# Reordering the routing tail of a fused attention and mixture-of-experts layer

## Chip, cores and metric

One core of one Trainium2 chip runs the whole layer as one launch. The metric is the device time of that launch in microseconds (us); lower is better. The number given is the median of several runs.

## What is computed

`B, T, D = 8, 128, 128`. A gated cross-attention, then a gated mixture-of-experts layer (MoE), all float32:

```python
x = x + tanh(g_xattn) * attn(layernorm(x), ctx, ctx)      # 16 heads of 8, causal
normed = layernorm2(x) * gamma + beta                     # on tanh-gated x
logits = normed @ router_w.T                              # 8 experts
gates  = softmax(top2(softmax(logits)))
out    = sum over the 2 chosen e: gate * swiglu_e(normed) # width 384
out    = out + swiglu_shared(normed)                      # width 128
x = x + tanh(g_ffn) * out
```

## The kernel before

Five instruction queues run side by side and meet at semaphores: TensorE (PE), VectorE (DVE), ScalarE (ACT), GpSimd (POOL) and SyncE (SP, which here only issues DMAs). Each works strictly in the written order, so the order below is part of the design. `b` counts batches (sequences), `n, m` tiles (`4n + m`), `i, c` the batch `i + c`, `w` the head sets of a pair of batches, `s = w % 4`.

**Attention** (`pair`, L966 on PE, L760 on DVE). Per batch four head sets: `scores` (L879), row maxima `negmax` (L621, DVE), `expo` (L479, ACT), transposes `weights_T` (L891), copy `p_out` (L487, ACT), `values` (L901) into bank `Ob` together with the denominators, then `weigh` (L627, DVE: reciprocal and product), `out_proj` (L914), `residual` (L635, DVE: new x and its variance). The queues work on several batches at once: in batch b's stretch, b-1 gets its residual and b-2 its normalisation (`rstd2`, `normed`, L375, L380, POOL), transpose `n_T` (L923), copy `n_out` (L617, DVE), `logits` (L931), top-2 (`top`, L650) and one-hot counts (`route`, L659); b-3 gets its `rank` (L935, PE) and its slots (`place`, L669). `keys` (L869) for b+2 follow in the bank `Qb`, which also holds logits of b-2; they wait through `routed(..., LG)` until those are copied. `v_route` counts the steps of `route`: LG (copy of the logits), MX, IX, OH, MB, CUM = 1 to 6.

**Routing.** Each token goes to two experts. `send` (L393, POOL) writes its two normalised rows by indirect DMA into `xg_d`, a DRAM buffer sorted by expert, with room for all tokens per expert. Rows are then processed in tiles of 128 of one expert; at most `TILES = 23`. The tile table says at which row of `xg_d` each tile starts (`rowi`) and which expert's down weights it takes (`goff`). It is made in two stages, `counts` (L699), `rows_table` (L710) and `take` (L724), tiny dependent DVE steps; `link` (L694) puts a semaphore wait behind each. Stage 0 is made from the first `BEHIND = 5` batches and gives `EARLY = 3` tiles that are certainly full; stage 1, from all eight, gives the rest.

**Experts.** Per tile: SP loads rows and gate/up weights (`load_tile`, L323, four buffers), PE transposes the rows (`tok_T`, L1016), ACT copies (`tok_out`), PE multiplies (`inner`, L1026, gate and up half), ACT applies SiLU (`gate_out`), DVE the product (`product`, L742), PE projects down (`down`, L1037, with the expert's offset that `load_offset` reads into a register, L1023), ACT copies (`rows_out`), POOL scatters (`scatter`) to `y_d`. The shared expert runs in halves of four batches (`shared_half`, `shared_down`, `shared_mul`, `shared_silu`, `shared_out`, `shared_add`).

**The tail** is an order written out by hand for each engine: PE from L1048, DVE from L783, ACT from L536, POOL from L422, SP from L333. It interleaves the end of attention, the last batches' routing, the three early tiles and the shared expert. Batch 7's normalisation is split: `rstd2` on POOL, `centred_last` and `normed_last` on DVE. Then tiles 3 to 22 run (`over_tiles`, L246: tiles 3 to 7, a loop over 8 to 15, the rest). At the end the rows of `y_d` come back, and `SUMMED` batches are added up on DVE (L839), `SCALED` ones on ACT and POOL.

In `over_tiles` PE's step is:

```python
if tile_in(n, m):
    if tile_in(n, m + 1):
        tok_T(n, m + 1)
    inner(n, m, 0)
    inner(n, m, 1)
if tile_in(n, m - 1) and not tile_is(n, m, EARLY):
    down(n, m - 1)
if tile_in(n, m) and m % 4 != 3:
    load_offset(n, m)
```

Of the kernel before, what the change touches and what calls it, by code (L numbers as in the profile page):

```python
# [18 lines left out]
SUMMED = (0, 2, 4, 5, 6, 7)  # L19
# [21 lines left out]
def gated_layer(nc, x_h, ctxT_h, vec_h, wsmall_h, wgu_h, wdn_h, const_h, out_h):  # L41
# [3 lines left out]
    with ctx:  # L45
# [62 lines left out]
        thr = sb("thr", [T, E, E])  # L108

        tots = sb("tots", [T, 2, E])  # L110
        over = sb("over", [T, E, E])
        nt = sb("nt", [T, 2, E])
        rem = sb("rem", [T, E])
        inc = sb("inc", [T, E])
        ts = sb("ts", [T, E])
# [4 lines left out]
        left = sb("left", [1, E - 1])  # L120
# [3 lines left out]
        eidf = sb("eidf", [1, TT])  # L124
        goff = sb("goff", [1, TT], i32)
# [50 lines left out]
        LG, MX, IX, OH, MB, CUM = 1, 2, 3, 4, 5, 6  # L176
# [9 lines left out]
        p_go, v_idle, v_zero = sem("p_go"), sem("v_idle"), sem("v_zero")  # L186
# [39 lines left out]

        def routed(eng, b, step):
            if b >= 0:
                eng.wait_ge(v_route, CUM * b + step)
# [47 lines left out]
        def _(sp):  # L277
# [45 lines left out]
            def load_tile(n, m):  # L323

                row = sp.value_load(rowi[0:1, bass.ds(4 * n + m, 1)])
                done(sp, pe_gT, n, m - 4)
                done(sp, v_si, n, m - 4)
                sp.dma_start(XG[:, m % 4, :], xg_d[bass.ds(row, T), :]).then_inc(gat[m % 4], 16)
                done(sp, pe_gu, n, m - 4)
                sp.dma_start(WG[:, m % 4, :], wgu_h[bass.ds((row >> (ROOM.bit_length() - 1)) << (D.bit_length() - 1), D), :])\  # L330
                  .then_inc(wgt[m % 4], 16)
# [22 lines left out]
        def _(pool):  # L354
# [38 lines left out]
            def send(b):  # L393

                pool.wait_ge(v_slot, b + 1)
                pool.wait_ge(st_f, 16 * (b + 2))
                if b == 0:
                    pool.wait_ge(v_idx, 1)
                if b == B - 1:
                    pool.wait_ge(v_n7, 2)  # L400
                for k in range(2):
                    pool.indirect_dma_start(xg_d, bass.IndirectOffsetOnAxis(sloti[:, b, k:k + 1], 0), nr[:, b, k, :], None,  # L402
                                            bounds_check=rows_end, oob_is_err=False)\
                        .then_inc(st_g if b < BEHIND else st_h, 16)
# [6 lines left out]
            def pair(i):  # L411
                for c in range(2):
                    if has(i, c + 2):
                        normalise(i, c + 2)
                    if has(i, c - 3):
                        send(i + c - 3)
# [5 lines left out]
            send(B - 3)  # L422
            rstd2(B - 2, 1)
            send(B - 2)
            send(B - 1)
# [36 lines left out]
        def _(act):  # L462
# [72 lines left out]

            shared_silu(0)  # L536
# [38 lines left out]
        def _(dve):  # L575
# [18 lines left out]
            def routing_constants():  # L594
# [3 lines left out]
                dve.scalar_tensor_tensor(thr[:, :, :], tiles.unsqueeze(2).to_broadcast((T, E, E)), float(ROOM // T),  # L598
                                         tiles.unsqueeze(1).to_broadcast((T, E, E)), ALU.mult, ALU.add).then_inc(v_const, 1)
                dve.scalar_tensor_tensor(nr[:, :, :, D].bitcast(i32).rearrange("p b k -> p k b"),  # L600
# [248 lines left out]
        def _(pe):  # L849
# [116 lines left out]
            def pair(i):  # L966
                for w in range(8):
# [3 lines left out]
                    if s == 0:  # L971
                        scores(i, c, (2, 3))
# [179 lines left out]
```

## Time and profile before

| what | value |
|---|---|
| median of 3 runs | 180.57 us (179.59 to 181.91) |
| the profiled execution | 181.02 us |
| its span, first to last instruction | 179.0 us |
| mean granted PE clock | 0.945 of full |
| PE busy | 147.3 us, 82% |
| DVE busy | 91.3 us, 51% |
| ACT busy | 85.1 us, 48% |
| POOL busy | 71.8 us, 40% |
| chain that ended last, by engine | PE 61%, DVE 12%, DMA 9%, issue 7%, POOL 5% |

The profile is one execution. Busy time counts an engine's own instructions; "issue" in the chain is time in which the engine waited for nothing that the profile shows. The granted clock is the share of full speed (2.4 GHz) that PE ran at; 0.50 is 1.2 GHz. Times in all rows count from the span's start.

### The profile page before, as it was taken

How to read it: one execution, taken by the hardware profiler on the slowest of the kernel's cores; microseconds unless marked ns; L12 is line 12 of the kernel's file. 1: busy time of each engine (PE TensorE's matmuls, PEld its weight loads, DVE VectorE, ACT ScalarE, POOL GpSimd, SP SyncE). 2: the span in 40 equal slices, each digit the busy share in tenths (PEclk: the TensorE clock that was granted, in tenths of full speed). 3: DMA queues.
4: the chain of work that ended last, by engine and by line, in shares of the span. 5: the costliest groups of instructions: out<-in, count | busy, mean ns of one | idle time of the engine just before them, and what ended most of it. 6: DMA issues, size and time to landing. Idle time of an engine off the chain costs nothing.

```text
span 179.0 us, 4292 instructions
## 1 busy us (share of the span) xinstructions
PE 147.3 (82%) x1341; PEld 106.4 (59%) x1356; DVE 91.3 (51%) x319; ACT 85.1 (48%) x259; POOL 71.8 (40%) x93
## 2 busy tenths in 40 slices
PE   7868798988979798899969789639999999998100
PEld 2423455545646564465547488439999999998100
DVE  0535346654848757485798587701332333332345
ACT  2002776755585665749771633222444444443430
POOL 4091000160471827436180836730373444444430
PEclk9999999999999999999996999975999999999955
DMA  6782650709739199401002811188658978841073
GB/s 173 203 127 68 69 122 10 127 4 139 115 95 152 36 157 211 62 0 33 2 18 48 273 35 33 63 245 276 170 188 203 280 251 242 231 149 34 0 236 117
DMA packets 24531, 22.37 MB, mean 125 GB/s; under 512 B 2095, under 2 KB 20788, under 8 KB 24512
## 3 DMA queue, kind: packets, MB, share of 16 engines
q1 hardware_dynamic: 22256, 19.06, 47.2%
q0 software_dynamic: 1248, 2.11, 3.5%
q10 hardware_dynamic: 1008, 0.96, 1.6%
q8 instruction: 11, 0.18, 0.5%
q14 instruction: 8, 0.07, 0.1%
HBM read 15.19 MB, written 7.38 MB: 126 GB/s over the span
## 4 chain that ended last, share of the span: by engine, by line
PE 61%; DVE 12%; DMA 9%; issue 7%; POOL 5%; ACT 3%; SPq 2%; POOLq 0%; DVEq 0%
PE bank L1034 16%; PE bank L888 9%; PE bank L1044 8%; PE bank L910 7%; PE bank L898 7%; PE bank L885 4%; DVE rec L630 3%; DMA X<-in_x 3%; DMA YG<-y_d 2%; PE bank L867 2%; POOL xg_d L402 2%; PE bank L872 2%; DMA XG<-xg_d 2%; PE bank L1019 2%; DMA xg_d<-nr,sloti 1%
## 5 line engine op out<-in xcount | busy, mean ns | idle before, releaser
L483 ACT ACTIVATE P<-bank,nm 128x128 f32<-128x128 f32 x128 | 36.8, 387 | 3.0 <-DVE nm L624 3.0
L1034 PE MATMUL bank<-gT,WG 128*128 128x128 f32 x276 | 37.6, 289 | 0.0
L1034 PEld LDWEIGHTS bank<-gT,WG 128*128 128x128 f32 x276 | 35.3, 204 | 0.1
L432 POOL DMA_INDIRECT y_d<-Y,sring x23 | 22.4, 972 | 30.4 <-issue 20.2
L624 DVE TENSOR_REDUCE nm<-bank 128x4 f32<-128x512 f32 x32 | 20.6, 685 | 20.2 <-PE bank L888 20.2
L490 ACT ACTIVATE PT<-bank 128x512 f32<-128x512 f32 x32 | 19.5, 609 | 16.5 <-PE bank L898 16.5
L746 DVE TENSOR_TENSOR gH<-gS,bank 128x384 f32<-128x384 f32 x23 | 12.7, 553 | 24.9 <-PE bank L1034 22.5
L378 POOL TENSOR_TENSOR r<-ve,mhalf 128x1 f32<-128x1 f32 x8 | 4.6, 572 | 49.1 <-DVE ve L647 49.1
L898 PE MATMUL bank<-cst,P 128*128 128x128 f32 x128 | 20.2, 282 | 0.4 <-ACT PT L490 0.2
L1044 PE MATMUL bank<-WD,gH 128*128 x138 | 19.5, 278 | 0.6 <-ACT Y L534 0.6
L402 POOL DMA_INDIRECT xg_d<-nr,sloti x16 | 16.4, 1028 | 7.6 <-DVE sloti L677 4.5
L1044 PEld LDWEIGHTS bank<-WD,gH 128*128 128x128 f32 x138 | 17.5, 193 | 1.5 <-issue 1.2
L888 PE MATMUL bank<-kz,qT 32*128 32x512 f32 x64 | 18.0, 640 | 0.0
L534 ACT ACTIVATE Y<-bank 128x128 f32<-128x128 f32 x23 | 6.4, 278 | 21.7 <-PE bank L1044 21.7
L898 PEld LDWEIGHTS bank<-cst,P 128*128 128x128 f32 x128 | 15.4, 149 | 1.6 <-issue 1.0
L529 ACT ACTIVATE gS<-bank 128x384 f32<-128x384 f32 x23 | 11.3, 491 | 8.6 <-PE bank L1034 8.5
L910 PE MATMUL bank<-PT,Vz 128*32 128x128 f32 x256 | 13.9, 289 | 1.7 <-DVE aT L633 1.6
L910 PEld LDWEIGHTS bank<-PT,Vz 128*32 128x32 f32 x256 | 5.1, 109 | 15.5 <-issue 9.8
L910 PE MATMUL bank<-PT,Oz 128*32 128x128 f32 x256 | 13.3, 279 | 0.0
L857 PE MATMUL bank<-idle 128*128 128x512 bf16 x35 | 10.4, 444 | 1.2 <-DVE idle L576 1.2
L471 ACT ACTIVATE qT<-bank 128x128 f32<-128x128 f32 x8 | 2.2, 278 | 17.4 <-PE bank L867 17.4
L630 DVE RECIPROCAL rec<-bank 128x128 f32<-128x128 f32 x8 | 7.7, 958 | 3.4 <-PE bank L910 3.4
(132 smaller groups left out, 194.4 us busy)
## 6 DMA issues: line engine op xcount, KB each, us to landing
WG<-in_wgu SPq DMA_DIRECT2D x23, 384.0 KB, 3.6
xg_d<-fill SPq DMA_DIRECT2D x8, 516.0 KB, 6.7
WD<-in_wdn SPq DMA_DIRECT2D x3, 512.0 KB, 7.9
XG<-xg_d SPq DMA_DIRECT2D x23, 64.5 KB, 3.0
cT<-in_ctxT SPq DMA_DIRECT2D x8, 64.0 KB, 2.4
X<-in_x SPq DMA_DIRECT2D x2, 256.0 KB, 4.9
YG<-y_d SPq DMA_DIRECT2D x4, 128.0 KB, 3.4
YG<-y_d ACTq DMA_DIRECT2D x4, 128.0 KB, 3.5
```

The lines of the kernel that those rows point to most:

```text
L402: pool.indirect_dma_start(xg_d, bass.IndirectOffsetOnAxis(sloti[:, b, k:k + 1], 0), nr[:, b, k, :], None, bounds_check=rows_end, oob_is_er ...
L432: pool.indirect_dma_start(y_d, bass.IndirectOffsetOnAxis(sring[:, m % 4:m % 4 + 1], 0), Y[:, m % 4, :], None, bounds_check=pairs_end, oob_ ...
L483: last = act.activation(P[:, w % 2, j, :], Sb[w % 4][:, j * T:(j + 1) * T], ACT.Exp, bias=nm[:, w % 4, j:j + 1])
L490: act.activation(PT[:, w % 2], Tb[:, :].rearrange("p (j t) -> p j t", j=ROWS), ACT.Copy)\
L624: dve.tensor_reduce(nm[:, w % 4, :], Sb[w % 4][:, :].rearrange("p (j t) -> p j t", j=ROWS), AX, ALU.max, negate=True).then_inc(v_max[w % 4 ...
L630: dve.reciprocal(rec[:, :], Ob[:, T:2 * T]).then_inc(v_rec, 1)
L746: dve.tensor_tensor(gH[:, m % 2, :], gS[:, m % 2, :], TU[m % 2][:, 0:F], ALU.mult).then_inc(v_h[m % 4], 1)
L888: pe.matmul(Sb[g][:, :], qT[r, c % 2, :], kz[r, c % 2].rearrange("p j t -> p (j t)"), start=False, stop=True).then_inc(pe_S[g], 1)
L898: last = pe.transpose(Tb[:, j * T:(j + 1) * T], P[:, w % 2, j, :], ident)
L910: last = pe.matmul(Ob[g, o:o + T], wide[:, s * T + 32 * j:s * T + 32 * j + 32], PT[:, w % 2, j, :], start=(s == 0 and o == 0), stop=(s == ...
L1034: last = pe.matmul(bk[:, f:f + T], WG[:, m % 4, o + f:o + f + T], gT[:, m % 2, :], start=True, stop=True)
L1044: last = pe.matmul(TY[:, 0:D], gH[:, m % 2, f * T:(f + 1) * T], WD[:, f, bass.ds(e, D)], start=(f == 0), stop=(f == FC - 1))
```

## The change

- **Early table.** `counts(0)` and the first two links of its table, now called `steps_to`, move to the head of the last batch on DVE, in front of its row maxima; the remaining part and `take` stand one head set later. `rank(4)` on PE moves in front of that batch's scores.
- **Links.** `counts` reads the totals straight from PSUM against one of two threshold tables; a scan over nine columns gives both ends of each expert's range; the second table takes ten links, and `goff` with its two steps is dropped: PE reads `rowi` and shifts out the expert.
- **Routing steps.** `top` reads logits from PSUM; their copy becomes the last step (LG is now 6, with MX to CUM 1 to 5). `rank` waits for MB of its batch and adds cum of the batch before.
- **Banks.** Batch 7's output projection goes to `Ob`, batch 6's logits too. `n_out` of batches 6 and 7 moves from DVE to ACT; ACT's first SiLU is a dummy on one column, ahead of them.
- **Tail order.** All five queues are written anew: `send` is split per row set, with one send ahead of batch 7's `rstd2` instead of two; SP loads tile weights ahead of tile rows; PE gets four `keep_on` matmuls in front of tile 3, and tile 3's gate half in front of the next transpose. `lgd` moves behind the tiles; the last sums run in pairs.

The diff, cut (declarations and comments on both sides left out):

```diff
-SUMMED = (0, 2, 4, 5, 6, 7)
+SUMMED = ((0,), (2,), (4, 5), (6, 7))
...
-        LG, MX, IX, OH, MB, CUM = 1, 2, 3, 4, 5, 6
+        MX, IX, OH, MB, CUM, LG = 1, 2, 3, 4, 5, 6
...
+        def logits_bank(b):
+            return Ob if b == B - 2 else Qb
...
 # SP
+            def load_row(n, m):
+                rows[place(n, m)] = sp.value_load(rowi[0:1, bass.ds(4 * n + m, 1)])
...
             sp.wait_ge(v_tab, 1)
+            for m in range(2):
+                load_row(0, m)
+                load_weights(0, m)
             sp.wait_ge(st_g, 16 * 2 * BEHIND)
-            for m in range(EARLY):
-                load_tile(0, m)
-            sp.wait_ge(v_tab, 3)
+            load_rows(0, 0)
+            load_rows(0, 1)
+            load_tile(0, 2)
+            sp.wait_ge(v_tab, 2)
+            load_row(0, 3)
+            load_weights(0, 3)
+            load_row(1, 0)
+            load_row(1, 1)
             sp.wait_ge(st_h, 16 * 2 * (B - BEHIND))
-            for k in range(EARLY, EARLY + 4):
-                load_tile(k // 4, k % 4)
+            load_rows(0, 3)
+            load_rows(1, 0)
+            load_weights(1, 0)
+            load_rows(1, 1)
+            load_weights(1, 1)
+            load_tile(1, 2)
...
 # POOL
-            send(B - 3)
+            send(B - 3, 0)
             rstd2(B - 2, 1)
-            send(B - 2)
-            send(B - 1)
+            send(B - 3, 1)
+            for b in (B - 2, B - 1):
+                for k in range(2):
+                    send(b, k)
...
 # ACT
+            act.activation(ready[:, :], tg[:, 0:1], ACT.Silu)
+            n_out(B - 2)
             shared_silu(0)
             tok_out(0, 0)
+            gate_out(0, 0)
             tok_out(0, 1)
-            gate_out(0, 0)
+            n_out(B - 1)
+            gate_out(0, 1)
             shared_out(0)
-            for m in range(1, EARLY):
-                if m + 1 < EARLY:
-                    tok_out(0, m + 1)
-                gate_out(0, m)
-                rows_out(0, m - 1)
+            tok_out(0, 2)
+            gate_out(0, 2)
             shared_silu(1)
-            rows_out(0, EARLY - 1)
+            for m in range(EARLY):
+                rows_out(0, m)
             shared_out(1)
...
 # DVE
             def top(b):
                 dve.wait_ge(pe_lg, b + 1)
-                dve.tensor_copy(lg[:, b, :], Qb[:, C_LG:C_LG + E]).then_inc(v_route, 1)
-                routed(dve, b, LG)
-                dve.max(mx8[:, b, :], lg[:, b, :]).then_inc(v_route, 1)
+                dve.max(mx8[:, b, :], logits_bank(b)[:, C_LG:C_LG + E]).then_inc(v_route, 1)
...
                 dve.tensor_tensor(cum[:, b + 1, :], cum[:, b, :], Mb[:, b, :], ALU.add).then_inc(v_route, 1)
+                dve.tensor_copy(lg[:, b, :], logits_bank(b)[:, C_LG:C_LG + E]).then_inc(v_route, 1)
...
+                    if s == 0 and i + c == B - 1:
+                        dve.wait_ge(v_zero, 1)
+                        dve.wait_ge(pe_rank, BEHIND)
+                        counts(0)
+                        steps_to(0, EARLY)
                     if s == 0:
                         negmax(i, w + 2)
                         negmax(i, w + 3)
...
-                    if s == 2 and has(i, c - 2):
+                    if s == 2 and has(i, c - 2) and i + c < B - 1:
                         top(i + c - 2)
                         route(i + c - 2)
                     if s == 3 and has(i, c - 1):
                         residual(i, c - 1)
-                    if i + c == BEHIND + 2 and s == 0:
-                        dve.wait_ge(v_zero, 2)
-                        counts(0)
-                    if i + c == BEHIND + 2 and s == 1:
+                    if s == 1 and i + c == B - 1:
                         rows_table(0, 0, EARLY)
                         take(EARLY)
...
+            top(B - 3)
+            route(B - 3)
             place(B - 3)
             weigh(last, 1)
             residual(last, 1)
             centred_last()
-            n_out(last, 0)
+            top(B - 2)
+            normed_last(0)
+            route(B - 2)
+            place(B - 2)
             shared_mul(0)
-            normed_last(0)
-            top(B - 2)
-            route(B - 2)
-            n_out(last, 1)
+            top(B - 1)
+            route(B - 1)
+            normed_last(1)
+            place(B - 1)
             out_indices(0, 0)
             product(0, 0)
-            place(B - 2)
-            normed_last(1)
-            top(B - 1)
-            route(B - 1)
-            out_indices(0, 1)
-            product(0, 1)
-            place(B - 1)
             counts(1)
-            out_indices(0, 2)
-            product(0, 2)
+            steps_to(1, REST)
             rows_table(1, EARLY, REST)
+            for m in (1, 2):
+                out_indices(0, m)
+                product(0, m)
             shared_mul(1)
...
 # PE
             def rank(b):
-                routed(pe, b, CUM)
+                routed(pe, b, MB)
+                if b >= 1:
+                    routed(pe, b - 1, CUM)
...
+                    if s == 0 and i + c == B - 1:
+                        rank(BEHIND - 1)
                     if s == 0:
                         scores(i, c, (2, 3))
...
             def load_offset(n, m):
-                offsets[place(n, m)] = pe.value_load(goff[0:1, bass.ds(4 * n + m, 1)], min_val=0, max_val=(E - 1) * D)
+                row = pe.value_load(rowi[0:1, bass.ds(4 * n + m, 1)], min_val=0, max_val=XROWS - T)
+                offsets[place(n, m)] = ((row >> (ROOM.bit_length() - 1)) & (E - 1)) << (D.bit_length() - 1)
...
             weights_T(last, 7)
+            values(last, 6)
             rank(B - 3)
-            values(last, 6)
             unit_done(pe, a_PT, last, 7)
             values(last, 7)
...
             shared_half(0, 0)
-            shared_half(0, 1)
-            placed(pe, B - 3, 1)
+            n_T(last, 0)
             out_proj(last, 1)
...
             tok_T(0, 0)
+            shared_half(0, 1)
             logits(B - 2)
+            inner(0, 0, 0)
             tok_T(0, 1)
             inner(0, 0, 1)
             n_T(last, 1)
+            inner(0, 1, 0)
+            rank(B - 2)
+            logits(B - 1)
+            pe.wait_ge(v_sh, 1)
+            inner(0, 1, 1)
+            rank(B - 1)
+            routed(pe, B - 2, LG)
             shared_down(0)
+            routed(pe, B - 1, LG)
+            shared_half(1, 0)
             tok_T(0, 2)
+            inner(0, 2, 0)
+            inner(0, 2, 1)
...
+            shared_half(1, 1)
             pe.wait_ge(a_sy, 1)
             down(0, 0)
             down(0, 1)
             down(0, 2)
             shared_down(1)
+            keep_on(4)
             tok_T(0, 3)
...
-                    if tile_in(n, m + 1):
+                    if tile_in(n, m + 1) and not tile_is(n, m, EARLY):
                         tok_T(n, m + 1)
                     inner(n, m, 0)
+                    if tile_is(n, m, EARLY):
+                        tok_T(n, m + 1)
                     inner(n, m, 1)
```

## Rows read from the trace of the kernel before

**Rows 1.** Stretches: us, busy PE, PEld, DVE, ACT, POOL (x), PEclk, DMA share, GB/s.

```profile
92.00:94.00 2.00, 0.46 (x5) 0.22 (x3) 1.83 (x7) 1.96 (x7) 1.70 (x2) 1.00 0.13 41
94.00:96.00 2.00, 1.89 (x22) 1.60 (x23) 1.72 (x12) 0.13 (x1) 0.10 (x1) 0.62 0.14 41
102.00:104.00 2.00, 0.59 (x6) 0.46 (x5) 1.90 (x7) 0.28 (x1) 1.68 (x3) 1.00 0.53 206
120.00:124.00 4.00, 4.00 (x20) 4.00 (x20) 0.62 (x2) 1.04 (x3) 0.00 (x0) 0.50 0.93 304
130.00:165.00 35.00, 34.60 (x306) 34.06 (x304) 11.07 (x33) 15.27 (x48) 17.01 (x18) 1.00 0.68 199
```

**Rows 2.** Chain that ended last: start, us, what ended there.

```profile
111.99 2.58 DMA xg_d<-nr,sloti
...
116.67 2.78 DMA XG<-xg_d
```

**Rows 3.** Time line, last attention batch: start, us, engine, line, operation, [idle before <-releaser].

```profile
89.59 1.29 DVE L624 TENSOR_REDUCE nm<-bank 128x4 f32<-128x512 f32 x2 [1.06 <-PE bank L888]
...
91.37 0.15 DVE L701 TENSOR_SCALAR tots<-bank 128x8 f32<-128x8 f32 x1
...
92.68 0.96 DVE L630 RECIPROCAL rec<-bank 128x128 f32<-128x128 f32 x1
...
94.11 0.43 PE L910 MATMUL bank<-PT,Vz 128*32 128x128 f32 x8 [1.65 <-DVE aT L633]
...
99.84 0.96 DVE L630 RECIPROCAL rec<-bank 128x128 f32<-128x128 f32 x1 [0.74 <-PE bank L910]
...
101.95 0.35 DVE L639 SCALAR_TENSOR_TENSOR X<-bank,tg,X 128x128 f32<-128x128 f32 x1 [0.82 <-PE bank L921]
```

**Rows 4.** Time line, tail.

```profile
102.88 0.15 DVE L647 TENSOR_SCALAR ve<-mv 128x1 f32<-128x1 f32 x1
...
103.93 0.59 POOL L378 TENSOR_TENSOR r<-ve,mhalf 128x1 f32<-128x1 f32 x1
...
109.86 0.17 DVE L672 TENSOR_TENSOR md<-M,bank 128x16 f32<-128x16 f32 x1 [0.56 <-PE bank L943]
...
111.10 1.88 PE L1007 MATMUL bank<-NT,wsm 128*128 128x512 f32 x4
...
113.83 0.40 DVE L719 TENSOR_SCALAR rowi<-rowf,first 1x20 int32<-1x20 f32 x1
...
115.78 0.33 SPq L330 DMA_DIRECT2D WG<-in_wgu  x1
...
119.76 2.77 PE L1034 MATMUL bank<-gT,WG 128*128 128x128 f32 x12
```

**Rows 5.** SP's tile loads at 90 to 130 us: first issue of rows; landing of rows, then weights.

```profile
96.48 0.38 SPq L328 DMA_DIRECT2D XG<-xg_d  x1
...
DMA to landing us min/median/max: 1.9/2.9/4.5
...
DMA to landing us min/median/max: 3.1/4.0/4.9
```

**Rows 6.** Time line, batch 5: copy of logits, keys for batch 7, last routing step.

```profile
76.49 0.15 DVE L653 COPY lg<-bank 128x8 f32<-128x8 f32 x1
...
77.37 0.49 PE L872 MATMUL bank<-cT,wsm 128*128 128x128 f32 x2
...
77.57 0.16 DVE L667 TENSOR_TENSOR cum<-cum,Mb 128x8 bf16<-128x8 bf16 x1
```

**Rows 7.** PE's register load per tile (min/median/max ns); time line where the loop begins.

```profile
L1024 PEldq TENSOR_LOAD <-goff x23: 296/302/495, 107.2 to 163.7; - x23
...
132.29 1.50 PE L1034 MATMUL bank<-gT,WG 128*128 128x128 f32 x12
...
135.07 1.58 PE L1034 MATMUL bank<-gT,WG 128*128 128x128 f32 x12
```

**Rows 8.** Time line, end: last sum.

```profile
176.73 0.35 DVE L844 SCALAR_TENSOR_TENSOR out_sb<-YG,c_g 128x128 f32<-128x128 f32 x1
```

More of the change, by code:

```diff
@@ L705, in counts @@
-                link(dve.tensor_tensor(rem[:, :], nt[:, stage, :], taken[:, :], ALU.subtract))
-                link(dve.tensor_tensor_scan(inc[:, :], cst[:, C_ON:C_ON + 1].to_broadcast((T, E)), rem[:, :], 0.0, ALU.mult,
+                if stage == 0:
+                    link(dve.tensor_reduce(rem[:, 1:E + 1], over[:, :, :], AX, ALU.add))
+                else:
+                    link(dve.tensor_reduce(nt[:, :], over[:, :, :], AX, ALU.add))
+                    link(dve.tensor_tensor(rem[:, 1:E + 1], nt[:, :], taken[:, :], ALU.subtract))
@@ L716, in rows_table @@
+            def rows_table(stage, t0, n):
                 link(dve.tensor_tensor(cj[:, 0:n, :], cmp[:, 0:n, :], jump[:, :].unsqueeze(1).to_broadcast((1, n, E - 1)), ALU.mult))
                 link(dve.tensor_reduce(sj[:, 0:n], cj[:, 0:n, :], AX, ALU.add))
-                link(dve.scalar_tensor_tensor(rowf[:, 0:n], cst[0:1, C_TL:C_TL + n], float(T), sj[:, 0:n], ALU.mult, ALU.add))
-                dve.tensor_scalar(rowi[:, t0:t0 + n], rowf[:, 0:n], first[0:1, 0:1], float(XROWS - T), ALU.add,
-                                  ALU.min).then_inc(v_tab, 1)
@@ L721, in rows_table @@
-                link(dve.tensor_reduce(eidf[:, 0:n], cmp[:, 0:n, :], AX, ALU.add))
-                dve.tensor_scalar(goff[:, t0:t0 + n], eidf[:, 0:n], float(D), None, ALU.mult).then_inc(v_tab, 1)
+                if stage == 0:
+                    dve.scalar_tensor_tensor(rowi[:, t0:t0 + n], cst[0:1, C_TL:C_TL + n], float(T), sj[:, 0:n], ALU.mult,
+                                             ALU.add).then_inc(v_tab, 1)
+                else:
+                    link(dve.scalar_tensor_tensor(rowf[:, 0:n], cst[0:1, C_TL:C_TL + n], float(T), sj[:, 0:n], ALU.mult, ALU.add))
+                    dve.tensor_scalar(rowi[:, t0:t0 + n], rowf[:, 0:n], first[0:1, 0:1], float(XROWS - T), ALU.add,
+                                      ALU.min).then_inc(v_tab, 1)
@@ L856, in keep_on @@
                 for _ in range(n):
-                    pe.matmul(Tb[:, :], idle[:, 0:T], idle[:, :], start=True, stop=True)
+                    pe.matmul(bank[5][:, :], idle[:, 0:T], idle[:, :], start=True, stop=True)
             def x_T(i, c):
@@ L920, in out_proj @@
                     pe.wait_ge(v_rt, 1)
-                pe.matmul(Mi[:, 0:D], aT[:, :], wo[:, :], start=True, stop=True).then_inc(pe_wo, 1)
+                pe.matmul((Ob if i + c == B - 1 else Mi)[:, 0:D], aT[:, :], wo[:, :], start=True, stop=True).then_inc(pe_wo, 1)
             def n_T(i, c):
@@ L942, in rank @@
                 if b in (BEHIND - 1, B - 1):
-                    last = pe.matmul(Mi[:, C_TOT:C_TOT + E], onesb[:, :], cum[:, b + 1, :], start=True, stop=True,
+                    pe.matmul(Mi[:, C_TOT:C_TOT + E], onesb[:, :], Mb[:, b, :], start=True, stop=False, skip_group_check=True)
+                    last = pe.matmul(Mi[:, C_TOT:C_TOT + E], onesb[:, :], cum[:, b, :], start=False, stop=True,
                                      skip_group_check=True)
```

153 lines of the change are left out of this document (79 added, 74 removed).

## Prediction

> **What bounds the kernel now.** I read the table of stretches first: where does TensorE (PE), the busiest engine, stand still, and where does it run slowly? In the expert tiles (130 to 165 us) it is busy 34.60 of 35.00 us at full clock, 306 matmuls, so 0.113 us each; a tile of 19 takes 2.12 us, and the stage ends when its first tile started plus a fixed time [rows 1]. So the change has to bring tile 3 forward, or nothing. Two stretches are not like that. At 92 to 94 us PE works 0.46 of 2.00 us, and at 94 to 96 the granted clock is 0.62; at 120 to 124 PE is busy throughout, but at 0.50, that is 1.2 GHz for 2.4 [rows 1].
>
> The chain that ended last says what tile 3 waited for: the last rows sent by POOL land at 114.57, then SP fetches tile rows issued at 116.67, and only then come tile 3's twelve matmuls [rows 2]. The time lines show how this became so late. At the head of the last attention batch VectorE (DVE) computes the early tile table in front of the reciprocal that PE waits for: first link 91.37, reciprocal 92.68, PE's next matmul 94.11 after 1.65 us of idling [rows 3]. In the tail POOL's rstd starts at 103.93, though its variance was issued at 102.88: two row sends stood in front of it [rows 2, 4]. Then come logits, top-2, ranks, slots (109.86), sends (last at 111.99), the second table (rowi at 113.83), weights at 115.78, tile 3 at 119.76 [rows 2, 4].
>
> **The change, part by part.** Times below are on the trace's clock, before then after.
>
> *Head of the last batch.* A link costs (92.68 - 91.37)/6 = 0.22 us [rows 3]. Five links (1.1 us) now stand in front of the row maxima, where DVE idled 1.06 us up to 89.59, waiting for the scores [rows 3]: nearly free, since rank(4) moves in front of the scores on PE too; four small matmuls there cost 0.1 us, and I give the maxima 0.1 later. Six links leave the place in front of the reciprocal: 92.68 becomes 91.65, PE's restart 94.11 becomes 93.05. The rest of that table and take() (seven links, 1.5 us) run while PE works again.
>
> *End of attention.* PE's gap shrinks from 1.65 to about 0.6 us, so I expect full clock; some 2.4 us of work and waits in 94 to 98 took 3.6 at 0.5 to 0.6. That gives 1.2 us. In front of the last reciprocal now stand top(5), route(5), place(5) and residual(6); residual(6) no longer waits behind the tables, and the nine 0.2 us steps end at 97.7, with PE's last values at 97.5. So that reciprocal goes from 99.84 to 97.7, and the last residual from 101.95 to 99.85 [rows 3]: 2.1 us.
>
> *POOL.* Of the sends pending, one (1.1 us) now stands in front of the last rstd. normed(6) ends about 98.65, 2.8 us sooner like the residual that feeds it, the send at 99.9, the variance arrives at 100.93, so rstd starts at 101.03 for 103.93: 2.9 us. The sends that now stand behind it have no reader before the second table's fetch, and POOL is through with them when the next slots come.
>
> *Ranking chain.* After: rstd and normed_last to 102.1; transpose 102.4; half of tile 1's matmuls (6 x 0.113) stand in front of rank(6) and logits(7), done 103.45; place(6), shared_mul (0.7), top(7), route(7), normed_last(1), place(7), some 13 steps of 0.2 us and two longer ones, end at 106.9. Before, place began at 109.86, so slots came at 110.4 [rows 4]: 3.5 us. The logits copy leaves the chain, and rank waits for Mb, not cum: 0.2 us each, in that sum. PE itself stands for about 1.2 us at the wait for shared_mul (tile 1's other half writes the bank that shared_mul reads), with rank(7) and all of shared_down queued behind it; rank(7) needs Mb(7), which comes later than that, so the wait sets nothing on DVE's chain.
>
> *Sends, table, fetch.* POOL's sends pitch at 1.28, last one 108.45 for 111.99, landed after the same 2.58 [rows 2, 4]: 111.0. Table two: product(0) 0.75, then ten links for the sixteen of counts and rows_table together; 2.6 us, so rowi at 110.2 for 114.2. SP then issues tile 3's weights at 111.0 for 115.78, and rows at 112.2. With the landings of this stretch (weights 3.1 to 4.9, median 4.0; rows 1.9 to 4.5, median 2.9 [rows 5]) both are there at 115.0.
>
> *PE up to tile 3.* From rank(7) at 105.6: shared_down twice (8 x 0.113 each), four 512-column passes twice over two halves (1.88 for two halves, 0.47 a pass [rows 4]), tile 2 (12 x 0.113), three downs (6 x 0.113 each), keep_on(4). keep_on's four 512-column bf16 matmuls are not seen in this place: between a 128-column matmul (0.113) and such a pass (0.47) they cost 0.45 to 1.9 in all, and I take 0.9, the middle of the scale. Sum 7.9 us, plus waits for gT(2) (0.5) and for the one bank that three downs share (1.2): 115.2. Transpose and copy 0.65: tile 3 starts at 115.9, for 119.76, which is **-3.9 us**. PE and the fetch are then within 0.3 us of each other.
>
> *Clock at tile 3.* Before, tile 3's matmuls took 2.77 us where 12 x 0.113 is 1.36, and tile 4 lies in the same half-clock stretch [rows 1, 4]: 2 x 1.41 = 2.8 us, of which I count 2.6, since the clock returns as tile 4 ends. Whether it goes hangs on PE's gaps. The gap of 1.65 us at 92 to 94, with 0.46 of 2.00 us busy, was followed by the half clock, and so was the sparse stretch ahead of 119.76; the one at 102 to 104, with 0.59 of 2.00 busy, was not [rows 1, 3]. In the new order I find none longer than the 1.2 us at shared_mul, and in front of tile 3 only 0.5 to 0.6 at a time, with keep_on filling the rest. I take **-2.6 us**; 0 is the other end (rival 1).
>
> *A cover that goes.* LG moves from first to last step of routing. keys() waits for LG, four times (batches 2 to 5). Before, the copy ended at 76.64 and keys ran at 77.37 straight behind PE's own values: no wait. Now the copy is issued behind cum, which without the first copy begins at 77.38; it ends at 77.6, and keys starts at 77.67 [rows 6]. PE is in order and is the chain there, so 0.3 us each, **+1.2 us**; bounds 0 (if the weights transposes had slack) and 1.6.
>
> *PE's queue in the tiles.* goff goes; PE now loads rowi and needs shift, mask and shift for the expert. Per tile the queue already spends 0.30 on the load [rows 7], and more on its range check and addresses, and the array does not notice, except on entering the loop, where two tiles start 2.78 us apart (132.29, 135.07 [rows 7]). Over 130 to 165 us the array idles 0.40 of 35 us, with that one stop, the loop's branches and the double loads in it [rows 1], so I take +0.2 in all; bounds 0 and 0.66 a tile (2.78 less 2.12).
>
> *The end.* Pairs of sums (4, 5) and (6, 7) interleave dependent steps: the last of them starts at 176.73 and takes 0.35 [rows 8]; each dependent step starts about that long after the one it reads, an independent one need not, 0.1 less for four of the eight: **-0.4 us** (0 to -0.5). The moved lgd steps run beside rows_out. The extra thr constant and the ScalarE Silu table (loaded behind the last P copy, for one in front of shared_silu) lie beside PE. Copies of normed tokens move to ScalarE, which waits for PE there anyway.
>
> Handoffs that I set at 0.05 us are up to 0.11 in the trace; ten of them, **+0.4 us**.
>
> Sum: -3.9 - 2.6 + 1.2 + 0.2 - 0.4 + 0.4 = **-5.1 us**. The profiled execution took 181.02 (span 179.0 and 2.0 around it), 0.45 over the median of the three, 180.57. From the median: **175.5 us**. Two per cent, what a measurement here can tell from no change, is 3.6 us.
>
> **Rivals.**
> 1. *The clock falls again before tile 3* (or at the 1.2 us wait for shared_mul). For: the two falls before came behind such gaps. Against: keep_on and the downs fill the last 4 us. Price 2.6: 178.1, within 2%.
> 2. *Rows behind weights.* SP now issues WG(0) and WG(1) before the rows of tile 0, and WG(3) before those of tile 3, on one queue. For: rows took up to 4.5 us to land [rows 5]. Tile 0's rows wait for send(4), which does not move, so they are issued at 96.4, just as before [rows 5]; 4.5 us later is 100.9, where PE, through with out_proj, wants them at 99.4; tile 3's at 116.7 for 115.2: 1.5 us either way, 177.0. Against: the median, 2.9, is enough. The Trainium skill, "DMA: Bandwidth & Descriptors", section "Queues, rings and completion order", says that on each DMA engine the descriptors of a queue are taken in ring order, which would put 768 KB in front of the first rows. By that rule the result is this rival's; the spread of landings here fits it but doesn't prove it.
> 3. *Slower: PE's instruction queue becomes the bound of the tiles.* Three register steps more per tile, on the engine whose 19 or 20 remaining tiles are the stage. If each tile came as late as the one at 135.07, it would cost 0.66 x 19 = 12.5 us: 188.0. It decides from 0.27 us a tile on (5.1/19). For: that the queue ran dry once. Against: the period is 2.12 in nearly all other tiles, whether or not they carry the loop's branch.
> 4. *The order only moves the waits*: the gain before tile 3 is 1.0 us and not 3.9, since PE, in order, stands at shared_mul and at the downs' single bank longer than I sum. For: DVE's chain between them has no spare time in my sum. Against: its steps are the same ones as before, only fewer. 178.4.
>
> **How the numbers follow.** Forecast 175.5 with 0.62; rival 1 0.17, rival 2 0.08, rival 3 0.05, rival 4 0.08. Lower end: no handoff loss, no keys wait, 180.57 - 6.7 = 173.9, and 0.3 for a shorter keep_on: 173.6. Upper end 178.9, past rivals 1, 2 and 4. Faster by over 2% means under 176.96: the forecast nearly whole, half of rival 2, some of rival 1: 0.70. Within 2%: 0.25. Slower: 0.05.
>
> **What would show it.** Right: the last batch's reciprocal about 1.0 us sooner, PE's gap there under 0.8 us; clock 1.00 from 94 us through tile 5; last send at about 108.5 and tile 3's matmuls at about 116, its twelve in 1.5 us; tiles at 2.12; keys() 0.3 us behind PE's values in four batches. Wrong: a clock of 0.50 in the first tiles (rival 1); tile 0's or 3's transpose released by the row fetch (2); a tile period over 2.2 (3); tile 3 later than 118 with a full clock (4).

## The result and the profile after

The changed kernel takes 177.56 us (median of 14 runs, 176.81 to 180.12); the kernel before, run beside it, 180.66. The ratio is 0.9878, 95% interval [0.9843, 0.9913]: faster by 1.2%, about 2.2 us, which is within 2% and less than half of the 5.1 forecast. In the two profiled executions the difference is larger: 181.02 to 177.17 us, spans 179.0 to 175.0. Below, medians are those of a kernel's own runs, and ratios are to the kernel before on the same chip (its medians there: 180.34, 180.47, 180.14). A few disturbed runs are left out of the ratios and, but for run 11, of the counts of clocks.

Stretches of the changed kernel, columns as in [rows 1]:

```profile
92.00:94.00 2.00, 1.58 (x22) 0.96 (x22) 1.90 (x7) 1.97 (x6) 1.45 (x2) 1.00 0.01 4
94.00:96.00 2.00, 1.94 (x36) 1.60 (x40) 1.76 (x10) 1.47 (x6) 1.04 (x2) 1.00 0.21 66
104.00:106.00 2.00, 0.95 (x11) 0.85 (x10) 1.43 (x7) 0.49 (x1) 0.71 (x1) 1.00 0.09 31
112.00:114.00 2.00, 1.10 (x8) 0.74 (x6) 1.15 (x2) 0.36 (x2) 0.72 (x1) 1.00 0.75 206
120.00:124.00 4.00, 4.00 (x37) 3.88 (x36) 1.41 (x6) 1.52 (x4) 0.99 (x1) 1.00 0.71 210
```

The head of the last batch is filled (1.58 of 2.00 busy for 0.46), and the clock is 1.00 (2.4 GHz) where it was 0.62 and 0.50 (1.2 GHz for part or all of the stretch). New thin places are 104 to 106 and 112 to 114. The time line, which answers to [rows 3, 4]:

```profile
92.64 0.96 DVE L667 RECIPROCAL rec<-bank 128x128 f32<-128x128 f32 x1
...
94.06 0.43 PE L960 MATMUL bank<-PT,Vz 128*32 128x128 f32 x8 [0.48 <-DVE aT L670]
...
98.55 0.96 DVE L667 RECIPROCAL rec<-bank 128x128 f32<-128x128 f32 x1
...
100.41 0.35 DVE L676 SCALAR_TENSOR_TENSOR X<-bank,tg,X 128x128 f32<-128x128 f32 x1 [0.58 <-PE bank L971]
...
100.55 0.30 PE L1080 MATMUL bank<-cst,XG 128*128 128x128 f32 x1 [0.18 <-DMA XG<-xg_d]
...
105.66 0.94 PE L1096 MATMUL bank<-gT,WG 128*128 128x128 f32 x6 [1.05 <-DVE sH L779]
...
106.43 0.18 PE L998 MATMUL bank<-Mb,ltb 128*128 128x8 bf16 x1
106.83 0.16 DVE L708 TENSOR_TENSOR md<-M,bank 128x16 f32<-128x16 f32 x1
...
109.12 0.97 POOL L428 DMA_INDIRECT xg_d<-nr,sloti  x1 [0.30 <-issue]
...
110.19 0.23 DVE L765 TENSOR_SCALAR rowi<-rowf,first 1x20 int32<-1x20 f32 x1
...
111.01 0.33 SPq L333 DMA_DIRECT2D WG<-in_wgu  x1
112.13 1.07 SPq L339 DMA_DIRECT2D XG<-xg_d  x2
...
111.34 0.83 PE L1106 MATMUL bank<-WD,gH 128*128 x6
112.95 0.93 PE L1106 MATMUL bank<-WD,gH 128*128 x6 [0.78 <-ACT Y L563]
114.66 0.93 PE L1106 MATMUL bank<-WD,gH 128*128 x6 [0.78 <-ACT Y L563]
114.96 0.15 DVE L785 COPY sring<-XG 128x1 int32<-128x1 int32 x1 [1.50 <-DMA XG<-xg_d]
...
116.53 0.81 PE L907 MATMUL bank<-idle 128*128 128x512 bf16 x3
117.18 0.27 PE L1080 MATMUL bank<-cst,XG 128*128 128x128 f32 x1
117.87 0.91 PE L1096 MATMUL bank<-gT,WG 128*128 128x128 f32 x6 [0.41 <-issue]
...
123.88 0.27 PE L1080 MATMUL bank<-cst,XG 128*128 128x128 f32 x1
```

Read it upwards from the end. Tile 3's transpose at 117.18 waited for no DMA: its rows, issued at 112.13, had landed at 114.96, when VectorE's copy from them could start. PE simply came late, through two downs that stood 0.78 us each behind ScalarE's copy. The fetch is no longer the bound in front of tile 3; PE is. From there on the tiles show the loads and steps on PE's queue ([rows 7]):

```profile
L1085 PEldq TENSOR_LOAD <-rowi x23: 297/303/493, 109.3 to 160.0; - x23
...
L1106 PEldq FUSED_REGOPS  x69: 46/46/77, 110.5 to 161.9; - x69
L1106 PEldq ALU_OP  x46: 36/36/47, 110.1 to 161.5; - x46
```

The two ALU steps a tile are new (the other kind is there 69 times in the kernel before, too). They stand at the down's own line, and 22 of the 23 pairs come right behind one of its waits: the shift and the mask are worked out where the offset is used, not where it is loaded.

### The profile page after: what moved, and what is told of

It reads as the page before. It is cut to its first block, busy times and chain, and to the rows that moved or that the text cites. A ratio compares the mean times of both kernels' runs of the same rounds, so it can differ in the third digit from the quotient of the medians.

```text
span 175.0 us, 4343 instructions
## 1 busy us (share of the span) xinstructions
PE 145.2 (83%) x1346; PEld 103.4 (59%) x1362; DVE 88.6 (51%) x306; ACT 86.0 (49%) x262; POOL 71.8 (41%) x93
## 4 chain that ended last, share of the span: by engine, by line
PE 65%; DVE 11%; DMA 9%; issue 7%; ACT 3%; POOL 2%; SPq 1%; DVEq 0%; POOLq 0%
PE bank L1096 18%; PE bank L938 10%; PE bank L1106 9%; PE bank L948 6%; PE bank L960 5%; PE bank L935 4%; DMA X<-in_x 3%; DVE rec L667 2%; DVE nm L661 2%; DMA YG<-y_d 2%; PE bank L1080 2%; PE bank L917 2%; PE bank L922 2%; DMA XG<-xg_d 2%; DMA xg_d<-nr,sloti 2%
## 5 line engine op out<-in xcount | busy, mean ns | idle before, releaser
L1096 PE MATMUL bank<-gT,WG 128*128 128x128 f32 x276 | 35.7, 279 | 1.9 <-DVE sH L779 1.0
L1096 PEld LDWEIGHTS bank<-gT,WG 128*128 128x128 f32 x276 | 32.8, 192 | 3.0 <-issue 1.8
L948 PE MATMUL bank<-cst,P 128*128 128x128 f32 x128 | 19.7, 277 | 0.6 <-ACT PT L519 0.4
L785 DVE COPY sring<-XG 128x1 int32<-128x1 int32 x23 | 3.5, 153 | 10.9 <-DMA y_d<-Y,sring 9.4
```

What stands on the lines that cost most here:

```text
L948: last = pe.transpose(Tb[:, j * T:(j + 1) * T], P[:, w % 2, j, :], ident)
L1096: last = pe.matmul(bk[:, f:f + T], WG[:, m % 4, o + f:o + f + T], gT[:, m % 2, :], start=True, stop=True)
```

## The experiments

They are numbered, and told of below as run 1 to 12; parts of the longer edits are cut. Two theories. **Fixed losses**: the keys' wait, the shared bank, PE's queue and tile 0's rows cost the missing time in every run. **Clock**: the forecast took too much for the clock, because it falls less often before, or still falls after the change.

**1. Keys.** The copy of the logits goes back to third place.

```diff
-        MX, IX, OH, MB, CUM, LG = 1, 2, 3, 4, 5, 6
+        MX, IX, LG, OH, MB, CUM = 1, 2, 3, 4, 5, 6
...
                 dve.max_index(ix8[:, b, :], mx8[:, b, :], logits_bank(b)[:, C_LG:C_LG + E]).then_inc(v_route, 1)
+                dve.tensor_copy(lg[:, b, :], logits_bank(b)[:, C_LG:C_LG + E]).then_inc(v_route, 1)
...
```

> The copy of the logits goes back to its old place behind the top-2 (third step of routing, not last). Theory A, fixed losses in every run: the keys of batches 2 to 5 again start straight behind TensorE's own values, the head of the last batch comes 1.1 us sooner (reciprocal 92.64 to 91.5), and tile 3 and the end follow nearly whole: 176.5 us for 177.56 (-1.1). Price: each ranking in the tail gets one 0.2 us step back, so -0.7 is possible. Theory B, the shortfall is the clock of some runs alone: time unchanged, since the loss of 1.1 in attention would be taken up by waits behind it.

Measured: 177.41 us, ratio 0.9862 [0.9814, 0.9910], an interval that overlaps the change's. Keys for batch 7, in the changed kernel and then without the late copy:

```profile
78.28 0.16 DVE L703 COPY lg<-bank 128x8 f32<-128x8 f32 x1
78.49 0.49 PE L922 MATMUL bank<-cT,wsm 128*128 128x128 f32 x2 [0.23 <-DVE lg L703]
```
```profile
77.53 0.49 PE L922 MATMUL bank<-cT,wsm 128*128 128x128 f32 x2
...
100.05 0.30 PE L1080 MATMUL bank<-cst,XG 128*128 128x128 f32 x1 [0.70 <-DMA XG<-xg_d]
```

A batch of attention takes 10.69 us again for 11.00: 4 x 0.31 = 1.24 us are back. But the time hardly moves. PE now waits 0.70 us for tile 0's rows (0.18 in the changed kernel's profile); allowing for a start 0.27 us later (first reciprocal 29.72 for 29.45), tile 3's transpose gains 0.77, and in this execution the gather that the last sums wait for (4.21 us for 3.58) used up most of that. A real wait was removed, and another was right behind it. How long that one is varies: in the profiles of the change and of runs 2, 3, 4, 10 and 12, whose order is the same up to there, it is 0.18 to 0.73 us.

**2. Filling the 1.05 us wait** for the shared product at 104.6.

```diff
+            keep_on(3)
             pe.wait_ge(v_sh, 1)
             inner(0, 1, 1)
```

> Three filling matmuls in front of TensorE's wait for the shared experts' product, where it stands 1.05 us (104.6 to 105.66). Theory B, the gaps of the new tail let the clock fall in about a third of the runs (mean clock 0.960 in those, 0.967 to 0.974 in the others, 1.7 us apart): the runs at 0.960 go away, the faster ones stay at 177.2, so the median comes down by 0.3 and the mean by 0.6. Theory A, fixed losses: nothing moves, or the filling itself, if it outlasts the wait, costs up to 0.4; the share of runs at 0.960 stays a third.

Measured: 178.04 us, ratio 0.9873 [0.9836, 0.9909], clock 0.967 to 0.973 in all six. By the ratio the time is the same. No run was at 0.960, but six runs are no proof that this gap had been the cause.

**3. A second bank for tile 1's down.**

```diff
...
-                done(pe, a_y, n, m - 1)
+                own = tile_is(n, m, 1)
+                if not own:
+                    done(pe, a_y, n, m - (2 if tile_is(n, m, 2) else 1))
+                bk = TX if own else TY
...
```

> Tile 1's down matmuls write the other PSUM bank, so that of the three downs in front of tile 3 only one still waits for ScalarE's copy of the one before. Theory A: the idle 2 x 0.78 us ahead of tile 3 goes; the fetch of tile 3's rows, landed at 114.96, is then what it waits for, and tile 3's matmuls go from 117.87 to about 116.4: -1.2 to -1.5 us, 176.2. Theory B: also gains where the clock falls in this sparse stretch, so -0.6 more in the mean and no run at 0.960. If the downs were hidden behind the fetch, nothing moves.

Measured: 176.61 us, ratio 0.9794 [0.9757, 0.9831]; no run below 0.969.

```profile
111.72 1.50 PE L1109 MATMUL bank<-WD,gH 128*128 x12
113.61 0.93 PE L1109 MATMUL bank<-WD,gH 128*128 x6 [0.38 <-DVE gH L791]
114.38 1.06 PE L1074 MATMUL bank<-wsm,sH 128*128 128x128 f32 x8
115.27 1.03 PE L907 MATMUL bank<-idle 128*128 128x512 bf16 x4
116.13 0.27 PE L1080 MATMUL bank<-cst,XG 128*128 128x128 f32 x1
```

Both waits for ScalarE are gone (0.38 for VectorE's product is left), tile 3's transpose comes 1.05 us sooner, and four filling matmuls take 0.86. That shows PE to be the chain here.

**4. The table of offsets back**, on DVE beside the chain; PE loads one offset and works out nothing.

```diff
...
+            def expert_table(t0, n):
+
+                dve.tensor_reduce(eidf[:, 0:n], cmp[:, 0:n, :], AX, ALU.add).then_inc(v_gf, 1)
+                dve.wait_ge(v_gf, 1 if t0 == 0 else 3)
+                dve.tensor_scalar(goff[:, t0:t0 + n], eidf[:, 0:n], float(D), None, ALU.mult).then_inc(v_gf, 1)
...
```

> The table of expert offsets comes back (two VectorE steps per part, off the chain), and TensorE loads one offset per tile with no shift, mask and shift. Theory A: the downs in front of tile 3 begin 0.2 us sooner each after their waits (0.4 to 0.6 in all) and the tiles of the loop take 2.12 and not 2.2 us (8 x 0.1), but the stop at the loop's entry (0.56) may come back: -0.5 to -1.2 us, 176.4 to 177.1. If TensorE's queue costs nothing in the tiles: same time. Theory B (clock): only the tail's part, 0.3.

Measured: 176.57 us, ratio 0.9799 [0.9762, 0.9836].

```profile
113.17 0.93 PE L1115 MATMUL bank<-WD,gH 128*128 x6 [0.56 <-ACT Y L565]
114.66 0.93 PE L1115 MATMUL bank<-WD,gH 128*128 x6 [0.56 <-ACT Y L565]
```

A down waits 0.56 and not 0.78. From tile 7's transpose to the last one (15 tiles) it is 31.85 us for 32.75. This sum is worth comparing over all profiles: the eight kernels with shift and mask lie at 32.67 to 32.90; the six with a table of offsets (before, runs 4, 6 to 9) at 31.85, 31.98, 32.03, 32.58, 32.62 and 32.86. So the table has a stop on entering the loop in some executions (32.58 and more) and not in others (32.03 and less), and the shift and mask cost 0.6 to 1.05 over the ones without it in all eight. They do so at the loop's tiles and the next one alone: the straight tiles behind take 2.12 us with them, too. The profile of the kernel before (32.58) was one of those with the stop.

**5. The transpose of tile 0 later on PE**, with the early copy.

```diff
...
-            tok_T(0, 0)
             shared_half(0, 1)
             logits(B - 2)
+            tok_T(0, 0)
```

> The early logits copy again, and the transpose of tile 0 moved on TensorE's queue behind the second half of the shared experts' first product and the logits of batch 6. With the copy alone the head of the last batch came 1.24 us sooner and tile 3 only 0.77, the rest going into the wait for tile 0's rows. Theory R (tile 0's rows, fetched behind the sends of batch 4, are in the chain once attention is faster): the logits of batch 6 no longer wait for them, tile 3 comes 0.4 to 0.5 sooner than with the copy alone, 176.9 us. Theory S (something else behind attention takes it up, such as the waits of the downs): the same time as with the copy alone, 177.4.

Measured: 176.98 us, ratio 0.9839 [0.9791, 0.9888]. Tile 3's transpose gains another 0.26 (aligned on the first reciprocal); the wait for the rows is gone from PE, and in its place tile 0's first matmuls wait 0.46 us for ScalarE's copy. So the profiles speak for theory R, at half its size; the runs alone don't decide between it and theory S, since the interval overlaps that of run 1.

**6. The four edits together; 7. the same without the filling.**

> The early copy, the later transpose, the second bank for tile 1's down and the table of offsets together. Fixed losses add up: -1.2 for the keys' wait, -1.0 for the bank, -1.0 for the offsets, 0.3 of it counted twice (offsets and bank both shorten the downs in front of tile 3): 174.6 us, tile 3's transpose at about 114.5. If the fetch of tile 3's rows is what is late next, the bank brings nothing and the sum is 175.5.

> The same without the four filling matmuls in front of tile 3. If they cover nothing but idle time (fetch theory), the time is that of the four edits together. If TensorE is the chain there, tile 3 comes up to 0.86 sooner (four matmuls took 0.86): 173.8. Clock theory: without them the clock falls to half in some runs (mean clock 0.96 for 0.97), which costs 1.7 each, so the median is the same or above.

```diff
             shared_down(1)
             done(pe, a_y, 0, 1)
-            keep_on(4)
             tok_T(0, 3)
```

Run 6 has the edits of runs 1, 3, 4 and 5 in one kernel; run 7 takes away one line more, the one shown here. Measured: 174.25 us, ratio 0.9674 [0.9631, 0.9718], and 174.11, 0.9666 [0.9625, 0.9706]; clock 0.968 to 0.975 in all twelve. Both beat both kernels. The fixed losses add up as expected. Tile 3, with the filling and without:

```profile
114.51 0.27 PE L1090 MATMUL bank<-cst,XG 128*128 128x128 f32 x1
115.35 0.91 PE L1105 MATMUL bank<-gT,WG 128*128 128x128 f32 x6 [0.57 <-ACT gT L555]
```
```profile
114.03 0.30 PE L1090 MATMUL bank<-cst,XG 128*128 128x128 f32 x1
115.23 0.91 PE L1105 MATMUL bank<-gT,WG 128*128 128x128 f32 x6 [0.89 <-ACT gT L555]
```

Without it the transpose comes 0.48 sooner, the matmuls 0.12, and the clock holds: the filling does nothing here, neither harm nor good.

**8. The kernel before with filling only**, to price the clock by itself.

```diff
+                if s == 0 and i + c == B - 1:
+                    unit_done(pe, a_PT, i, w + 1)
+                    keep_on(6)
...
             down(0, 2)
+            keep_on(6)
             shared_down(1)
+            keep_on(4)
             tok_T(0, 3)
+            done(pe, a_gT, 0, 3)
+            keep_on(8)
```

> The kernel before, with filling matmuls only, in the places where TensorE stood still: six at the head of the last batch, ten in front of tile 3's rows, eight in front of tile 4's. Nothing of the new order. Clock theory: most of what the change gives is the clock; runs at a mean clock of 0.965 to 0.972 like the changed kernel's (0.944 to 0.957 before), and 177.6 to 178.0 us. Order theory: tile 3 is bound by its fetch, so only its and tile 4's matmuls gain (2 x 1.4 us where they ran at half clock, less where they did not): 178.5 to 179.5, and the rest of the change's gain is the order's.

Measured: 178.94 us, ratio 0.9941 [0.9909, 0.9973], clock 0.967 to 0.976. Its stretches:

```profile
92.00:94.00 2.00, 1.08 (x8) 0.72 (x8) 1.83 (x7) 1.96 (x8) 1.70 (x2) 1.00 0.14 41
94.00:96.00 2.00, 2.00 (x27) 1.26 (x26) 1.72 (x13) 0.24 (x1) 0.22 (x1) 1.00 0.10 33
120.00:124.00 4.00, 3.52 (x31) 3.33 (x30) 0.78 (x3) 1.54 (x4) 0.00 (x0) 1.00 0.96 301
...
122.07 0.33 PE L1022 MATMUL bank<-cst,XG 128*128 128x128 f32 x1 [0.48 <-DMA XG<-xg_d]
```

The whole clock is back and brings 0.6%, 1.1 us of 180.47 (0.5 to 1.6). That is half of what the change gave; neither "most of it" nor the 2.6 of the forecast. But it is the price in the old order: tile 5's transpose now waits for its rows, and comes at 122.07 for 122.32, so most of what tile 3 gains by the clock goes into this wait. What the clock is worth with the rows of the new order, this run does not show.

**9. The same with one exchange**: half of tile 3 ahead of tile 4's transpose (the eight filling matmuls there became three).

```diff
-                    if tile_in(n, m + 1):
+                    if tile_in(n, m + 1) and not tile_is(n, m, EARLY):
                         tok_T(n, m + 1)
                     inner(n, m, 0)
+                    if tile_is(n, m, EARLY):
+                        keep_on(3)
+                        tok_T(n, m + 1)
                     inner(n, m, 1)
```

> The kernel before with the filling matmuls (178.94 us) and one edit of the change's order alone: the first half of tile 3's matmuls ahead of the transpose of tile 4, which waited 2 us for its rows. Theory P (the single exchange behind the fetch carries much of what the order gives): half a tile's matmuls and the copy go from behind tile 4's rows to in front of them, -0.7 to -1.3 us, 177.6 to 178.2. Theory Q (the earlier slots and sends carry it): rows land no sooner, so at most 0.3.

Measured: 179.33 us, ratio 0.9946 [0.9918, 0.9974]: no gain, theory Q. The profile shows tile 3's matmuls waiting 1.51 us for their weights in the new place, and tile 5's transpose at 122.28 for 122.07; rows that land no sooner set the tiles whatever stands in front of them.

**10. Shift and mask, meant to go where the entry is loaded.**

```diff
-                offsets[place(n, m)] = ((row >> (ROOM.bit_length() - 1)) & (E - 1)) << (D.bit_length() - 1)
+                offsets[place(n, m)] = pe.snap(((row >> (ROOM.bit_length() - 1)) & (E - 1)) << (D.bit_length() - 1))
```

> The changed kernel with the expert's shift, mask and shift worked out into a register where the table entry is loaded, ahead of the waits of the down matmuls, and not behind them. If it is the place of the steps that cost (they stood behind the wait for ScalarE's copy): 0.2 us less at each of three downs, tile 3 some 0.4 us sooner, and tiles at 2.12 as with the table of offsets: 176.6 to 177.0. If it is their number, the loop's tiles stay at 2.2 or grow, and only the tail's 0.4 is gained or nothing.

Measured: 178.18 us, ratio 0.9893 [0.9869, 0.9916], no better than the change; tile 3's transpose at 117.21, 15 tiles in 32.90. But the steps did not move:

```profile
L1106 PEldq ALU_OP  x46: 36/36/47, 110.2 to 161.7; - x46
```

They stand at the down's line as before, 22 of the 23 pairs right behind a wait, and the downs wait 0.78 us again. So this run repeats the change, and whether the place or the number of the steps costs stays open. What they cost behind a wait is shown by run 4: 0.22 us a down.

**11. The five table steps back in front of the reciprocal.**

```diff
-                    if s == 0 and i + c == B - 1:
+                    if s == 1 and i + c == B - 1:
                         dve.wait_ge(v_zero, 1)
                         dve.wait_ge(pe_rank, BEHIND)
                         counts(0)
                         steps_to(0, EARLY)
```

(moved down, in front of `weigh`.)

> The changed kernel with the five table steps put back in front of the last batch's reciprocal, where six stood before. By the forecast's sum: reciprocal 1.1 us later, TensorE's gap there 1.6 to 1.7 us again, the clock at half for a stretch in attention's end (mean clock 0.960 and less in all runs), and slots, sends and tile 3 later by 1.0 to 1.5: 178.6 to 179.3. If tile 0's rows (fetched behind the sends of batch 4) set the end of attention anyway, only 0.3 to 0.5 of it is seen.

Measured: 179.16 us, ratio 0.9928 [0.9890, 0.9967], 0.5% above the change's by the ratio, 1.6 us by the medians; the intervals overlap.

```profile
94.00:96.00 2.00, 0.77 (x17) 0.60 (x18) 1.86 (x8) 1.38 (x5) 1.11 (x2) 1.00 0.12 39
96.00:98.00 2.00, 1.80 (x27) 1.39 (x27) 1.72 (x11) 0.60 (x1) 0.39 (x1) 1.00 0.35 67
...
95.23 0.42 PE L960 MATMUL bank<-PT,Vz 128*32 128x128 f32 x8 [1.52 <-DVE aT L670]
...
102.40 0.30 PE L1080 MATMUL bank<-cst,XG 128*128 128x128 f32 x1 [0.87 <-DMA XG<-xg_d]
```

The gap is back (1.52 us), the reciprocal comes 1.0 later (93.80, aligned on the first one), nearly as the sum says, tile 3's transpose 1.7, more than expected. But the clock stays at 1.00 behind that gap. I expected it to fall in all runs; of twelve it was 0.951 to 0.961 in three and 0.968 to 0.976 in nine.

**12. The last sums in the old order.**

```diff
-SUMMED = ((0,), (2,), (4, 5), (6, 7))
+SUMMED = ((0,), (2,), (4,), (5,), (6,), (7,))
```

> The changed kernel with the last sums in the order of before, each pair of dependent steps in a row. By the forecast 0.4 us of the end comes back: 178.0. If the last sums wait for the last gathers, which land one after the other, nothing: 177.56.

Measured: 178.50 us, ratio 0.9925 [0.9886, 0.9964]; the interval overlaps the change's, so the runs alone don't decide. The profiles do for the sums themselves: from the first sum of batch 4 to the start of the last sum it is 2.62 us here (171.61 to 174.23), 2.48 before [rows 8], and 2.05 in the changed kernel:

```profile
170.44 0.81 DVE L889 SCALAR_TENSOR_TENSOR YG<-YG,c_g,X 128x128 f32<-128x128 f32 x2 [0.22 <-DMA YG<-y_d]
...
172.22 0.61 DVE L894 SCALAR_TENSOR_TENSOR out_sb<-YG,c_g 128x128 f32<-128x128 f32 x2
```

(the last sum of that pair of rows starts at 172.49). From there to the end it is 2.51 us, for 2.31 with the old order: the last two sums now start 0.27 us apart, for 0.65, their stores follow each other 0.39 us apart on SP's queue, and 0.2 is given back.

## Why the prediction fell short

The sum was -5.1. Along the two profiles it came to -4.0, and against typical runs to -2.2 by the ratio (-3.1 by the medians). Two steps of it failed: PE's sum up to tile 3, which the forecast had level with the fetch, and the size of the clock term. Along the profiles 0.4 us are missing at tile 3's start (the handoffs counted in), 0.4 at the clock and 0.25 at the end; the rest of the miss lies between the profiled executions and the typical ones (before 181.02 for a median of 180.66, after 177.17 for 177.56), and there the clock differs from run to run.

| term | forecast | profiles |
|---|---|---|
| tile 3's start, keys' wait included | -2.7 | -1.9 |
| clock at tiles 3 to 6 | -2.6 | -2.2 |
| PE's queue in the tiles | +0.2 | +0.2 |
| the end | -0.4 | -0.15 |
| handoffs | +0.4 | in the first |

The clock's row is the time from tile 3's first matmul to tile 7's transpose, 6.01 us after (117.87 to 123.88) for 8.18 before (from 119.76 to this line), the exchange of tile 3's half and tile 4's transpose included:

```profile
127.94 0.27 PE L1019 MATMUL bank<-cst,XG 128*128 128x128 f32 x1
```

- **Head of the last batch**: right. Reciprocal 92.64 (91.65 and the keys' 1.1 are 92.75), PE's gap 0.48, clock 1.00; run 11 puts the edit back and the reciprocal loses 1.0 us.
- **A cover that goes**: right to a tenth, 4 x 0.31 for 4 x 0.3. But it was counted whole in the end, and run 1 shows that 0.47 us of it has other waits behind it by tile 3, and by the runs perhaps more. The ranking chain had 0.6 to 0.9 us more in hand than I summed (slots cast from 107.23 to 107.53 for an end at 106.9 + 1.2), so rowi (110.19) and the rows of tile 3 (114.96) came when they would have come by the sum without the keys' wait.
- **PE up to tile 3**: this step failed. From rank(7) to the transpose I summed 9.6 us; it took 10.75 (106.43 to 117.18). The waits for the bank that three downs share were 1.2 in my sum: the second and third down start 1.61 and 1.71 us after the one before, for 0.68 of matmuls each, which is 1.96. Of the 0.76 that lacked, 0.44 are the register steps behind the copy (0.78 for 0.56 in run 4, twice); the rest is not taken apart. With the keys' 1.2 and the handoffs' 0.4 the sum puts tile 3's matmuls at 117.5; they came at 117.87. I wrote that PE and the fetch are within 0.3 us; PE was 2.2 later, so its excess went straight into the time. Run 3 shows it.
- **Clock at tile 3**: sized from one execution. 2.6 was right for it (2.2 came). But the profiled execution's 0.945 is one of the worse: of 55 runs of the kernel before with a listed clock, 12 are at 0.947 or less (median 180.73) and 43 at 0.951 or more (180.05). And in the changed kernel 4 of 13 runs are at 0.960 or 0.961 (178.6 to 179.4), the other nine at 0.967 to 0.974 (176.8 to 177.7): what rival 1 foresaw, in some runs, though no profile shows where. Run 8 prices the clock alone, in the old order, at 1.1, since part of what full speed gives there goes into the wait for rows. I took a share of a distribution for a constant, and moved the base to the median without moving the term.
- **PE's queue in the tiles**: right in size and wrong in reason. I kept the loop's stop and added 0.2; the stop went and 0.95 of small delays came, at the loop's tiles and the next one. Since the stop is in only some executions of the kernel with a table, the true price against these is 0 to 1 us (run 4).
- **The end**: the pairs give 0.43 as forecast; 0.2 of it is lost behind the last sum, at the stores, which I had not followed.
- **Tile 0's rows**, the place of rival 2: I wrote that send(4) does not move. It moved with the keys' wait, so the rows were issued at 97.33 for 96.48 and PE waited for them, 0.18 us in the changed kernel's profile, 0.73 in run 12 with the same order there. Nothing shows the weights ahead of them as the cause, though: tile 0's rows, behind two weight loads, took 3.09 us and tile 3's, behind one, 2.83, within the 1.9 to 4.5 of [rows 5]. The Trainium skill, "DMA: Bandwidth & Descriptors", section "Queues, rings and completion order", has descriptors of a queue taken in ring order; no run here shows that this held the rows back.
- **Rivals 3 and 4**: the queue costs nothing like 0.66 a tile, but up to 0.06 on the mean (0.9 in 15). Rival 4 had the right place (the downs' bank) and too large a price.

What is left open: which gap lets the clock fall in the changed kernel. The four kernels with shorter waits at the downs (runs 3, 4, 6, 7) have no run of 24 below 0.968; the seven others built on the change have 11 of 59 at 0.959 to 0.961. That points to the downs, but runs 2 and 10, with the gaps at the downs unchanged, had none in twelve either, and no profile caught such a run.

## What to carry to other kernels

A term read off one profile (a clock stretch, a stop, a landing) is a sample: before it goes into a sum, ask in how many runs it is there, for which the clock listed with each run is enough. When two chains meet within a fraction of a microsecond, sum the one that is in order with its handoffs, since its excess counts whole. And a wait that is removed is worth only the distance to the next one (0.77 us of 1.24 at tile 3 for the keys), so edits are to be tried together as well: here the keys, the bank and the table brought 0.3, 1.5 and 1.4 us alone by the ratio, the later transpose 0.4 over run 1, and all four together 3.7, about their sum. An edit that brings nothing is to be looked up in the trace first: that of run 10 had not moved the steps at all.

## What was not expected of the hardware

The order of a kernel does not decide alone over TensorE's clock: the kernel before, unchanged, runs at a mean clock of 0.945 or of 0.954. Behind 1.65 us of idling it fell in the kernel before [rows 1, 3], behind 1.52 in the same place in the profile of run 11 it did not; these two gaps also differ in length and in the work around them (0.46 and 0.77 of 2.00 us busy), so they alone prove nothing. The Trainium skill, "TensorE: Matmul & The Clock Gate", section "What's actually happening", says that the monitor's window runs freely, so that a kernel meets it at another phase in each run; the two groups of mean clocks for one kernel agree with that, though no run here shows the phase itself.

Two register steps of 36 ns in front of a matmul group [the queue rows above] made a down that had to wait start 0.22 us later (0.78 for 0.56 in run 4), and a tile not 0.1 but up to 0.2 us longer in the loop.
